# Eight half-height broadcast loads against four full-height ones, for the gate rows of the second expert layer

## What was changed

The two loads of a piece become one load of 512 KB whose source is a three-level pattern: 2 halves, 64 copies (step zero), 1024 contiguous values. Its destination is the whole tile, 128 partitions by 1024 values. The wait in `weigh` is for one load in place of two. Bytes, order of the pieces and destinations are the same.

```diff
                     for q in range(4):
-                        for h in range(2):
-                            sp.dma_start(wide_area[s][q][64 * h:64 * (h + 1), :].bitcast(F32).rearrange("p (c s) -> p c s", c=WIDE),
-                                         cw_rows[s][h, WIDE * q:WIDE * (q + 1), :].partition_broadcast(64))\
-                                .then_inc(wide_loaded[s][q], 16)
+                        rows = cw_rows[s][:, WIDE * q:WIDE * (q + 1), :].rearrange("h c s -> h (c s)")
+                        sp.dma_start(wide_area[s][q][:, :].bitcast(F32), rows.unsqueeze(1).to_broadcast([2, 64, WIDE * S]))\
+                            .then_inc(wide_loaded[s][q], 16)
...
                 def weigh(x):
                     s, n, chunks = unit(x)
                     q, c = divmod(chunks[0], WIDE)
-                    dve.wait_ge(wide_loaded[s][q], 32)
+                    dve.wait_ge(wide_loaded[s][q], 16)
```

## What the kernel has to compute

```python
def body(y, p):
    w1e, b1e, w3e, b3e, w2e, b2e, we = p          # one of E1 = 32 experts, inner width 64
    h = jax.nn.silu(xf @ w1e + b1e) * (xf @ w3e + b3e)
    return (y + we[:, None] * (h @ w2e + b2e), None)
y, _ = jax.lax.scan(body, y0, (w1, b1, w3, b3, w2, b2, cw.T))   # cw: tokens x 32 gate weights
z = jax.nn.silu(xf @ sw1 + sb1) * (xf @ sw3 + sb3) @ sw2 + sb2  # shared expert
```

## The kernel as it stood

| | |
|---|---|
| time, median of 3 runs | 230.61 us (230.34 to 230.81) |
| time of the profiled execution | 230.51 us |
| its span, slowest core | 228.7 us (cores: 227.5 to 228.7) |
| PE busy | 220.2 us, 96% of the span |
| PEld, DVE, ACT, POOL busy | 194.8, 176.1, 146.8, 78.2 us |
| HBM read, written | 22.07, 0.33 MB |
| chain that ended last | PE 73%, DVE 19%, DMA 3%, issue 3% |
| granted TensorE clock, all cores | 1.00 |

### Its profile

The page is one execution under the profiler, slowest core; times in us unless marked ns, Lnnn a source line. Parts: engine busy times, 40 slices in busy tenths (PEclk is TensorE's granted clock), DMA queues, the critical chain, the costliest instruction groups (busy, mean ns, idle before and its releaser), DMA issues.

```text
span 228.7 us, 5497 instructions; the slowest of 8 cores (227.5 to 228.7 us)
## 1 busy us (share of the span) xinstructions
PE 220.2 (96%) x1878; PEld 194.8 (85%) x1878; DVE 176.1 (77%) x532; ACT 146.8 (64%) x380; POOL 78.2 (34%) x130
## 2 busy tenths in 40 slices
PE   8989999999999999999999999899999899999995
PEld 6877878778886789999999999876777689998995
DVE  4799998899879956567558185893798998998592
ACT  2548989999889872499535624669757835635320
POOL 5669999999985404100010202101110000000000
PEclk9999999999999999999999999999999999999999
DMA  4999970003591099518400110601000007700960
GB/s 108 264 114 325 337 245 1 0 3 95 159 304 59 12 274 154 125 19 232 146 0 0 49 46 3 185 0 26 23 0 4 3 7 186 183 0 34 217 148 23
DMA packets 7368, 23.53 MB, mean 103 GB/s; under 512 B 1781, under 2 KB 3470, under 8 KB 6574
## 3 DMA queue, kind: packets, MB, share of 16 engines
q1 hardware_dynamic: 6046, 14.90, 25.6%
q0 software_dynamic: 1120, 8.19, 12.9%
q10 hardware_dynamic: 176, 0.09, 0.2%
HBM read 22.07 MB, written 0.33 MB: 98 GB/s over the span
## 4 chain that ended last, share of the span: by engine, by line
PE 73%; DVE 19%; DMA 3%; issue 3%; POOL 0%; ACT 0%; SPq 0%; DVEq 0%; POOLq 0%
PE bank L730 12%; PE bank L547 10%; PE bank L542 7%; PE bank L674 7%; PE bank L544 6%; PE bank L543 6%; PE bank L638 5%; PE bank L928 4%; PE bank L686 3%; PE bank L795 3%; PE bank L559 3%; DMA wqkv<-cw_rows 2%; PE bank L827 2%; PE bank L841 2%; DVE xn L1372 2%
## 5 line engine op out<-in xcount | busy, mean ns | idle before, releaser
L1110 ACT ACTIVATE h_area<-bank,b 128x256 f32<-128x256 f32 x64 | 25.6, 476 | 26.4 <-PE bank L730 19.9
L730 PE MATMUL bank<-w,h_area 128*128 128x128 f32 x256 | 32.4, 275 | 0.0
L1069 ACT ACTIVATE probs<-bank,nmax 128x256 f32<-128x256 f32 x64 | 29.8, 484 | 3.4 <-DVE nmax L1449 2.8
L730 PEld LDWEIGHTS bank<-w,h_area 128*128 128x128 f32 x256 | 30.7, 192 | 0.0
L1155 ACT ACTIVATE k_area<-bank,b 128x256 f32<-128x256 f32 x34 | 15.9, 477 | 19.9 <-PE bank L544 18.8
L1207 POOL TENSOR_TENSOR rstd<-var,minus_half 128x2 f32<-128x2 f32 x8 | 5.6, 703 | 65.6 <-DVE var L1367 65.6
L542 PE MATMUL bank<-xT_l,w_h 128*128 128x256 f32 x88 | 26.2, 298 | 0.3 <-DVE w L1744 0.3
L1076 ACT ACTIVATE probs<-probs,rsums 128x256 f32<-128x256 f32 x56 | 25.2, 519 | 0.9 <-DVE rsums L1460 0.9
L544 PE MATMUL bank<-xT_h,w_h 128*128 128x256 f32 x88 | 24.8, 282 | 0.0
L1127 ACT ACTIVATE probs<-bank 128x512 f32<-128x512 f32 x32 | 18.3, 601 | 5.9 <-PE bank L827 5.7
L1449 DVE TENSOR_REDUCE nmax<-bank 128x2 f32<-128x512 f32 x32 | 21.5, 679 | 0.5 <-PE bank L638 0.2
(11 more groups left out here) (224 smaller groups left out, 576.4 us busy)
## 6 DMA issues: line engine op xcount, KB each, us to landing
w_h<-in_w POOLq DMA_DIRECT2D x1, 2176.0 KB, 11.0
stage<-in_w SPq DMA_DIRECT2D x4, 544.0 KB, 5.0
stage<-in_w SPq DMA_DIRECT2D x4, 512.0 KB, 6.9
w<-in_w SPq DMA_DIRECT2D x1, 2048.0 KB, 19.9
w_0h<-in_w POOLq DMA_DIRECT2D x1, 2048.0 KB, 13.8
w_0l<-cw_rows SPq DMA_DIRECT2D x8, 256.0 KB, 6.1
wqkv<-in_zeros POOLq DMA_DIRECT2D x1, 1536.0 KB, 12.2
wqkv<-cw_rows SPq DMA_DIRECT2D x6, 256.0 KB, 6.3
```

The lines of the kernel that those rows point to most:

```text
L730: mm = pe.matmul(bank[4 + ee % 2][:, t * D:(t + 1) * D], hT[:, (ee % 2) * 4 + c, t * P:(t + 1) * P], w2_0[:, 4 * (ee % E0) + c, :], start= ...
L1069: act.activation(prob[:, i % 4, t, :], s_bank(i)[:, t * S:(t + 1) * S], ACT.Exp, bias=nmax[:, i % 4, t:t + 1], accum_out=psums[:, i % 4, t ...
L1110: act.activation(hT[:, c % 8, :], bank[n % 2][:, c % 2 * S:(c % 2 + 1) * S], ACT.Gelu, bias=b1_0[:, c % C0:c % C0 + 1]).then_inc(hid0_read ...
```

## On the chip

The edit cost 23.1% of the run time.

| | before | after |
|---|---|---|
| time, median | 230.71 us (4 runs) | 284.75 us (4 runs) |
| ratio | | 1.231, 95% interval 1.227 to 1.235 |
| profiled execution: time, span | 230.51, 228.7 us | 285.04, 283.3 us |
| PE busy | 220.2 us (96%) | 234.4 us (83%) |
| DVE busy | 176.1 us | 176.6 us |

The kernel is 23% slower, within the range that was given (273 to 328 us) and near its 288. The chip has a slower state that some executions fall into (one of the four after, with 306.53 us): every ratio here is of fast runs alone, every median of all runs. From the page after: the bytes per second of the 40 slices, the chain by engine and line, and two groups of instructions.

The account below looks back on a forecast made before the run. TensorE was taken to bound the kernel, 96% busy. Two sets of four 10.5 us pieces on two engines end near 276.5; with the tail 283, plus 1.9 outside the span 285, put at 288 us, range 273 to 328.

Parts of the forecast that it names:

- 25 GB/s for an engine: New gate-weight loads: an estimated rate on each of two DMA engines free of the other fourteen's traffic.
- 10.5 us for a piece: New loads: 262 KB on each of two engines takes 10.5 us, 13.7 at 19 GB/s, 17.5 at 15.
- the spread of the range: Whole kernel: slower engines stretch 285 us to 310 at 19 GB/s an engine and 341 at 15; range 273 to 328.
- the first four pieces (those of sequence 0) end near 232: First set of loads: issue from 187.8 us, data from about 190, four pieces of 10.5 us, end near 232.
- the weights of sequence 1 come behind the third piece: Between the sets: VectorE's order puts these weights behind the third piece, so the second set starts near 234.5, not 209.4.
- the 234.5 forecast: Second set of loads: starts near 234.5 us, not 209.4, as its weights' store queues behind the fourth piece.
- The tail from the last weighing on: Kernel's end: the last two weighings take 1.3 us, then 5.2 us from the last weighing's end to the span's end.
- The sum: Whole kernel: second set ends near 276.5, the tail brings 283, plus 1.9 us outside the span, 285 us.
- the 3 us added on top: Whole kernel: 288 us said in place of the summed 285, because slower engines would stretch it.
- the price of the other side: New loads on all sixteen engines: first piece up to 0.5 us sooner, 230.4 us; chances 0.05 faster, 0.07 within 0.2%.

## Afterwards

### Why the forecast of a large loss was right

The main cause: the merged load's source begins with a level of two rows, and it runs on two of the sixteen DMA engines in place of sixteen. While the new loads ran, their queue kept 13.1% of the sixteen engines busy (2.1 engines), with two packets under way at any moment, and moved 53 GB/s, where the old ones had 96.0% and 231 GB/s. With the gate weights stored twice, so that the same 512 KB loads had four source rows, the share was 25.3%, four packets were under way, and a piece (the gate weights of four chunks, 512 KB) landed every 5.0 us in place of 10.0 (251.07 us in all). With sixteen source rows the share was 93.0% and the kernel took 233.73 us. With 128 copies of one row as a plain source, the gate weights of the odd experts left out, it took 231.39, 0.27% above the kernel before (0.15 to 0.39%). With the two rows kept and the loads cut back to eight of 256 KB it still took 288.87. So neither the size, nor the number, nor the merging costs more than a microsecond or two of the 54. The profile has no row for each engine, so which two they are isn't shown, and that they are two full ones is read from the shares and from the packets under way.

The Trainium skill, "DMA: Bandwidth & Descriptors", in "Why a DMA increments its semaphore by 16 and not by 1", says that the engines used are the largest number up to 16 that divides the slowest level of both sides. By that rule two rows get 2 engines, four get 4 and sixteen get 16, and the shares above agree (12.5% and 25% would be exact).

Point by point:

- The forecast took 25 GB/s for an engine, above the 15 and 19 that the busy sixteen had shown, and so 10.5 us for a piece. It was 26 GB/s and 10.0 us. The guess was that two engines are freer than sixteen; rows at full load gave only bounds for it, and the spread of the range came from there. That the count of engines alone makes them slower isn't borne out: with the plain source of 128 copies all sixteen moved some 410 GB/s, 26 an engine, while the second and third piece landed. What held the old loads at 15 an engine was not settled.
- It had the first four pieces (those of sequence 0) end near 232. The fourth was weighed (multiplied in by VectorE) from 232.62. Here two errors cancel: the first piece was weighed 13.7 us after the first issue where 12.7 were allowed, and the later ones came faster.
- It had the weights of sequence 1 come behind the third piece and their store queue behind the fourth. Both are in the trace: the gate's last copy comes 6.5 us after the third landing, and the store's last packets start at 232.15, when the fourth piece's end. The second set was then issued from 232.82, 1.7 us before the 234.5 forecast, and its last weighing started at 276.34, where 276.5 was forecast. That this agrees to 0.2 us is luck: the forecast gave the set four times 10.5, 42 us, with nothing for the time before its first bytes, and from issue to last weighing it took 43.5 (13.4 to the first weighing, then three times 10.0).
- With the new loads in sequence 1 alone the kernel took 261.51 us: the second set costs about 30 us by itself, the first some 23 by putting it off.
- The tail from the last weighing on was priced at 1.3 + 5.2 = 6.5 us and took 283.3 - 276.34 = 7.0. This too is partly chance. The 5.2 was read where TensorE still had 39 products in its last 4.3 us; now it had 16, each more than twice as long, as the rows below show.
- The sum came to 285 us; the 3 us added on top, for engines that might be slower, were not needed. 284.75 was measured.
- The step that missed is the price of the other side. It said that if the load were spread over all engines, the first piece would land up to 0.5 us sooner, for one issue less, and the kernel take 230.4 us. With such a load (the 128-copy source) the first weighing came 6.3 us after the first issue in place of 6.15, and the kernel was 0.6 us slower, not faster. Halving the issues took nothing from the path: before, the second issue was over at 188.9 us and the first packet only started at 189.7, 1.9 us after the first issue, and with the single load it started 1.9 us after the issue as well.

How TensorE met the waiting. Stretches of the kernel after, from the view by windows (busy us and count of each engine, granted clock, DMA share, GB/s), the first of them while it waited for the first piece and the second its last work:

```profile
196.00:204.00 8.00, 0.69 (x3) 0.69 (x4) 1.44 (x3) 1.93 (x3) 0.00 (x0) 0.68 0.13 47
...
277.00:281.00 4.00, 3.78 (x16) 3.49 (x16) 1.02 (x4) 0.00 (x0) 0.00 (x0) 0.53 0.00 0
```

And the last stretch of TensorE before:

```profile
222.00:226.30 4.30, 4.30 (x39) 4.11 (x37) 1.84 (x4) 0.00 (x0) 0.00 (x0) 1.00 0.00 0
```

The last 16 products of the kernel after took 3.78 us, 236 ns each, behind a wait of 6.3 us and at a granted clock of 0.53, close to the lower of the clock's two levels, 1.2 GHz of 2.4. Before, 39 products took 4.30 us, 110 ns each, at 1.00. At the full level those 16 would have taken 1.8 us, so the clock costs about 2 us at the end. Elsewhere it is nearly hidden: the products of a piece (3.7 us) are done long before the next piece lands, 10 us later. Only ahead of the gate's last copy, at 229.09, did VectorE wait for TensorE on the path to the second set, and that was 0.62 us; the granted clock from 222 to 232 us was 0.83.

### What to carry to other kernels

Before two transfers are merged, look at the outermost level of both access patterns, and not at bytes or instructions: a leading level of 2 made 53 GB/s out of 231. The sign of it in a profile is a flat rate with a DMA share near k/16 (k the size of that level: 13.1% for 2 and 25.3% for 4) beside an engine that waits. And when the old loads made VectorE wait only 0.8 us, merging them has no more than that to give, even if it is done rightly: here it gave nothing.

### What the runs showed of the hardware that was not expected

- Issuing a load can block the queue. An issue took 0.45 to 0.60 us before; in the kernel after, the third of a set took 8.4 us and the fourth 10.5, about the time of one piece. At 198.49, when the third was over, no piece had landed. So the sync queue let only some three of these loads be under way. In consequence the output of sequence 0, which VectorE had finished by 241.4, was only issued at 252.96, with no effect on the end.
- A set's first piece comes late by more than its transfer: with two engines 13.7 and 13.4 us from first issue to first weighing (then 10.0 a piece), with four 9.7 and 10.4 us (then 5.0), a difference of 3.4 to 5.4 us. Some 2 us of it pass before the first packet starts (2.4 in the first set of two engines, 1.9 in that of four); the rest was not tested.
- 2 KB runs in place of 4 KB on the same two engines put the landings 10.36 us apart (weighings at 259.44 and 269.80 us in the kernel with 256 KB loads) in place of 10.0.
